# Attention pass: seven columns looked up instead of six, 0/1 rows made by ScalarE; softmax pass: five and four columns instead of four and four, 0/1 rows of five of seven classes made by ScalarE

## The diff under test

In the attention pass K becomes 7, looked up in groups of 2, 2, 2 and 1, and GpSimd fetches 9 columns instead of 10. The 0/1 rows are no longer made by VectorE: ScalarE makes all seven classes with a Square for each class and one Relu over all, which is 1 - (2(key - lane))^2 cut off at zero. The two halves share four columns of the buffer for the 0/1 rows, so ScalarE starts after the first two groups have been looked up. In the softmax pass K becomes 5 and 4 in the two halves, in three groups; VectorE still makes two classes, and ScalarE makes five. The diff, cut to its core:

```diff
+WIDE_LIT, EARLY = 5, 2
 ON_CHIP = {16: (10, 9), 32: (7, 7)}
 FIRST_GROUP = {16: 4, 32: 3}
 CLASSES = 4
@@ -1186,13 +1187,15 @@
...
     LABEL0, Z = 1 + C, C + 1
     SUMS, WIDE = LABELS + C, LABELS + 2 * C
-    K, G = 6, 3
+    K, G = 7, 4
+    MOST, EARLY_GROUPS = 2, 2
+    SHARED = EARLY_GROUPS * MOST
     GATHERED = B - K
-    ONE_HOTS = 1 + WIDE_CLASSES
-    FIRST_HELD = ONE_HOTS + 3
-    SECOND_MADE = ONE_HOTS + 2 + B + 1
+    FIRST_MADE, FIRST_HELD = 1, 4
+    SECOND_MADE = FIRST_HELD + B
     THIRD_MADE = SECOND_MADE + 6
-    SCORED = THIRD_MADE + 7
+    FOURTH_MADE = THIRD_MADE + 2
+    SCORED = THIRD_MADE + 9
...
         rank, key, slot = pair("a_rank", [P, B]), pair("a_key", [P, B]), pair("a_slot", [P, K])
         keys = pair("a_keys", [P, K * P], F16)
...
@@ -1237,8 +1241,12 @@
 
         def columns(h, g):
 
-            first = g * (K // G) if h else (g - 1) % G * (K // G)
-            return slice(first, first + K // G)
+            early = g < EARLY_GROUPS
+            first = g * MOST if h else K - SHARED + g * MOST if early else (g - EARLY_GROUPS) * MOST
+            return slice(first, min(first + MOST, K if h or early else K - SHARED))
...
@@ -1254,7 +1262,7 @@
 
             def next_keys(h, i):
 
-                sp.wait_ge(stepped, INIT + per * (2 * i + h - 1) + ONE_HOTS)
+                sp.wait_ge(lit.sem, lit.base + 2 * i + h + 1)
                 load_keys(h, 2 * i + h + 2)
 
...
+            def light(h, n, loads):
+
+                act.wait_ge(spread_keys[h], 16 * loads)
+                for q in range(WIDE_CLASSES):
+                    ins = nc.scalar.activation(one_lo[h][:, q, :], keys[h][:], ACT.Square, bias=sig["lane_bias"][:, q:q + 1], scale=2.0)
+                ins.then_inc(squared.sem, 1)
+                act.wait_ge(squared.sem, squared.base + n + 1)
+                nc.scalar.activation(one_lo[h][:], one_lo[h][:], ACT.Relu, bias=sig["ones"][:, 0:1], scale=-1.0).then_inc(lit.sem, 1)
+
...
             stage(0, 0)
+            light(0, 0, 1)
             with act.Fori(0, IT) as i:
                 for h in range(2):
...
                     stage(1 - h, (n + 1) * B)
+
+                    act.wait_ge(looked, G * n + EARLY_GROUPS)
+                    light(1 - h, n + 1, i + 1 + h)
 
                     act.wait_ge(gathered[h], 16 * GATHERED * (i + 1))
                     stage_index(h, (n + 2) * B)
...
@@ -1391,7 +1412,8 @@
                 for h in range(2):
                     n = 2 * i + h
 
-                    for g, free in enumerate((SECOND_MADE, THIRD_MADE)):
+                    pe.wait_ge(lit.sem, lit.base + n + 1)
+                    for g, free in enumerate((THIRD_MADE, FOURTH_MADE)):
                         pe.wait_ge(stepped, INIT + per * (n - 1) + free)
                         multiply(h, g)
 
@@ -1402,24 +1424,19 @@
                         ins = nc.tensor.matmul(flat(p_label[h][:, cut, :]), label[h][:], flat(w_labels[:, cut, :]), start=True, stop=True)
                     ins.then_inc(labelled, 1)
 
-                    pe.wait_ge(stepped, INIT + per * n + 1)
-                    multiply(h, 2)
+                    for g, free in enumerate((FIRST_MADE, SECOND_MADE)):
+                        pe.wait_ge(stepped, INIT + per * n + free)
+                        multiply(h, 2 + g)
...
                     pick(0)
 
-                    dve.wait_ge(spread_keys[1 - h], 16 * (i + 1 + h))
-                    one_hots(1 - h, step)
-                    assert done[0] == ONE_HOTS
                     one_slots(1 - h, step)
                     after(at=1)
...
                     after()
                     gather(2)
+                    pick(3)
+                    assert done[0] == FOURTH_MADE
+                    after()
+                    gather(3)
                     dve.wait_ge(gathered[h], 16 * GATHERED * (i + 1))
...
@@ -1679,14 +1702,16 @@
 
 
     S, W, Z = C + 1 + EDIM, C + 2 + EDIM, C + 1
-    KS = (4, 4)
+    KS = (5, 4)
     GATHERED = [B - K for K in KS]
-    FIRST = 2
-    GROUPS = [[slice(0, FIRST), slice(FIRST, K)] for K in KS]
-    MOST = [FIRST, max(KS) - FIRST]
-    FIRST_MADE, ONE_HOTS = 1, 1 + WIDE_CLASSES
-    SECOND_MADE = ONE_HOTS + 8
-    SCORED = SECOND_MADE + 8
+
+    GROUPS = [(slice(0, 2), slice(2, 4), slice(4, 5)), (slice(0, 2), slice(2, 3), slice(3, 4))]
+    G = 3
+    OWN = WIDE_CLASSES - WIDE_LIT
+    FIRST_MADE, ONE_HOTS = 1, 1 + OWN
+    SECOND_MADE = ONE_HOTS + 7
+    THIRD_MADE = SECOND_MADE + 3
+    SCORED = THIRD_MADE + 8
     MADE = SCORED + 1
     per = MADE + 4
...
@@ -1740,11 +1766,15 @@
                 of = edge["keys"][bass.ds(n * B, KS[h]), :].rearrange("k e -> (k e)").unsqueeze(0)
                 sp.dma_start(keys[h][:], of.broadcast_to([P, KS[h] * P])).then_inc(spread_keys[h], 16)
 
+            def renew(h, n):
+
+                sp.wait_ge(stepped, INIT + per * (n - 1) + ONE_HOTS)
+                sp.sem_inc(sig["rounds"].sem, 1)
+                sp.wait_ge(lit.sem, lit.base + n + 1)
+                load_keys(h, n + 2)
+
             def store(h, i):
                 n = 2 * i + h
-
-                sp.wait_ge(stepped, INIT + per * (n - 1) + ONE_HOTS)
-                load_keys(h, n + 2)
...
@@ -1789,16 +1822,30 @@
                 nc.scalar.activation(keep[h][:], edge["keep"][:, bass.ds(at, B)], ACT.Copy)
                 nc.scalar.activation(at_dst[h][:], edge["at_dst"][:, bass.ds(at, B)], ACT.Copy).then_inc(staged[h], 1)
 
+            def square(h, classes):
+                for q in classes:
+                    ins = nc.scalar.activation(one_lo[h][:, q, :], keys[h][:], ACT.Square, bias=sig["lane_bias"][:, q:q + 1], scale=2.0)
+                return ins
+
+            def light(h, n):
+                act.wait_ge(squared.sem, squared.base + n + 1)
+                nc.scalar.activation(one_lo[h][:, OWN:WIDE_CLASSES, :], one_lo[h][:, OWN:WIDE_CLASSES, :], ACT.Relu, bias=sig["ones"][:, 0:1], scale=-1.0).then_inc(lit.sem, 1)
+
...
             with act.Fori(0, IT) as i:
                 for h in range(2):
                     n = 2 * i + h
 
-                    act.wait_ge(gathered[h], 16 * GATHERED[h] * (i + 1))
-                    stage_index(h, (n + 2) * B)
+                    act.wait_ge(looked, G * (n + 2))
+                    act.wait_ge(spread_keys[h], 16 * (i + 2))
+                    square(h, range(OWN, OWN + EARLY))
 
                     act.wait_ge(stepped, INIT + per * n + SCORED)
                     nc.scalar.activation(p_factor, exps[h][:, 0:B], ACT.Exp)
@@ -1806,6 +1853,12 @@
                     act.wait_ge(activated, 2 * n + 1)
                     nc.scalar.activation(carried[:, :, 1:B], repeat(factor[h][:, B + 1:2 * B], S), ACT.Copy).then_inc(activated, 1)
 
+                    act.wait_ge(gathered[h], 16 * GATHERED[h] * (i + 1))
+                    stage_index(h, (n + 2) * B)
+
+                    square(h, range(OWN + EARLY, WIDE_CLASSES)).then_inc(squared.sem, 1)
+                    light(h, n + 2)
+
                     act.wait_ge(stepped, INIT + per * (n + 1))
...
 
+            pe.sem_inc(looked, G)
             with pe.Fori(0, IT) as i:
                 for h in range(2):
                     n = 2 * i + h
 
-                    pe.wait_ge(stepped, INIT + per * (n - 1) + ONE_HOTS)
+                    pe.wait_ge(lit.sem, lit.base + n + 1)
+                    pe.wait_ge(stepped, INIT + per * (n - 1) + SECOND_MADE)
                     multiply(h, 0)
+
+                    pe.wait_ge(stepped, INIT + per * (n - 1) + THIRD_MADE)
+                    multiply(h, 1)
 
                     pe.wait_ge(stepped, INIT + per * (n - 1) + MADE + 1)
                     pe.wait_ge(loaded[h], 16 * (B // PACK) * (i + 1))
@@ -1836,12 +1895,13 @@
                         ins = nc.tensor.transpose(flat(attr[h][:, g * PACK:(g + 1) * PACK, :]), attr_t[h][:, g, :], sig["ident"][:])
                     ins.then_inc(turned, 1)
 
-                    multiply(h, 1)
+                    pe.wait_ge(stepped, INIT + per * n + FIRST_MADE)
+                    multiply(h, 2)
...
         @block.vector
         def _(dve):
             def one_hots(h, step):
-                for q in range(WIDE_CLASSES):
+                for q in range(OWN):
                     step(nc.vector.tensor_scalar(one_lo[h][:, q, :], keys[h][:], sig["lanes"][:, q:q + 1], None, ALU.is_equal))
...
@@ -1867,18 +1927,19 @@
                         dve.wait_ge(stepped, INIT + per * n + (done[0] - back if at is None else at))
 
                     def pick(g):
-                        many = KS[h] - FIRST if g else FIRST
-                        slots = p_slots[g][:, 0:many, 0:Z * WIDE_CLASS].rearrange("p k (c s) -> p k c s", s=WIDE_CLASS)
+                        many = GROUPS[h][g].stop - GROUPS[h][g].start
+                        slots = p_slots[(h + g) % 2][:, 0:many, 0:Z * WIDE_CLASS].rearrange("p k (c s) -> p k c s", s=WIDE_CLASS)
```

(96 more changed lines are left out.)

## What the kernel has to compute

```python
# second layer: attention
node_feat = x[row] * x[col]
att = sigmoid(leaky_relu(node_feat @ attention_weight) + leaky_relu(ef @ edge_attention_weight))
wef, wnf, wsf = ef * att, x[col] * att, x[row] * att
# sums, means and maxima of these by row and by col, then one product
...
# fourth layer: softmax over the edges of each destination
z = x @ Wn
e = edge_attr @ We
score = leaky_relu((z @ att_src)[src] + (z @ att_dst)[dst] + e @ att_edge, 0.2)
alpha = softmax of score over the edges of one dst
out = segment_sum((z[src] + e) * alpha[:, None], dst) + x
```

## The kernel as it stood

| what | us |
|---|---|
| median of 3 executions | 13175.56 (13164.94 to 13176.28) |
| profiled execution: its own time | 13143.99 |
| profiled execution: span of the trace | 13141.1 |
| TensorE matmuls busy in the span | 9611.4 (73%) |
| VectorE busy | 10879.0 (83%) |
| ScalarE busy | 5677.8 (43%) |
| GpSimd busy | 8951.3 (68%) |
| attention, 5500 to 5900 us: PE, DVE, ACT, POOL busy of 400 | 278.35, 327.23, 159.75, 307.68 |
| softmax, 11500 to 11900 us: PE, DVE, ACT, POOL busy of 400 | 334.98, 369.75, 134.88, 306.15 |
| granted TensorE clock in those two stretches | 0.84, 0.95 |

### Its profile

How to read it: one execution, slowest core, us unless ns; L and a number is a source line. 1 busy time by engine, 2 the same in 40 slices (tenths; PEclk the granted TensorE clock), 3 DMA queues, 4 the chain that set the end, 5 groups by cost and what they waited for, 6 DMA issues and landing times. The chain is left out here.

```text
span 13141.1 us, 215767 instructions
## 1 busy us (share of the span) xinstructions
PE 9611.4 (73%) x59425; PEld 8161.8 (62%) x59425; DVE 10879.0 (83%) x23907; ACT 5677.8 (43%) x15747; POOL 8951.3 (68%) x9054
## 2 busy tenths in 40 slices
PE   5666667777757767676766454897997999588886
PEld 4555556666645555555555112897997999577775
DVE  8888878888858888888888897897896988599997
ACT  3444434444423333434333332675775555233332
POOL 6777757777757777777777201677776777577776
PEclk8888869999968888888888565998998999699997
DMA  3333323443423333333333775221221222133332
GB/s 91 87 87 87 90 68 117 122 122 120 124 59 103 101 97 101 103 96 103 96 102 95 256 272 186 49 59 45 58 58 45 56 56 56 29 83 86 87 87 67
DMA packets 627763, 1250.19 MB, mean 95 GB/s; under 512 B 201329, under 2 KB 380982, under 8 KB 577122
## 3 DMA queue, kind: packets, MB, share of 16 engines
q1 hardware_dynamic: 322624, 922.04, 20.3%
q0 software_dynamic: 290752, 265.79, 11.3%
q10 hardware_dynamic: 14337, 61.82, 1.3%
HBM read 482.46 MB, written 768.08 MB: 95 GB/s over the span
## 5 line engine op out<-in xcount | busy, mean ns | idle before, releaser
L1059 PE MATMUL p_slots<-part,one_lo 128*128 128x208 f32 (+1 forms) x20384 | 2729.0, 296 | 178.3 <-ACT one_lo L1026 128.5
L1059 PEld LDWEIGHTS p_slots<-part,one_lo 128*128 128x128 f32 x20384 | 2690.3, 191 | 217.1 <-ACT one_lo L1026 129.4
L1005 POOL DMA_INDIRECT rows<-gcn_table,index x2156 | 2129.2, 988 | 803.9 <-issue 573.1
L1386 PE MATMUL a_p_slots<-att_part,a_one_lo 128*128 128x456 f32 x8232 | 2007.3, 408 | 588.5 <-DVE y L1449 505.1
L1386 PEld LDWEIGHTS a_p_slots<-att_part,a_one_lo 128*128 128x128 f32 x8232 | 1740.3, 214 | 958.5 <-DVE y L1449 684.5
L1317 POOL DMA_INDIRECT sent<-a_out_rows,a_place x1568 | 1587.4, 1012 | 494.8 <-issue 474.8
L623 PE MATMUL p_slots<-x_part,key_lo 128*128 128x448 f32 x6916 | 1652.0, 393 | 114.7 <-DVE scratch L752 78.3
L557 POOL DMA_INDIRECT msg<-x_rows,index x1372 | 1309.4, 954 | 509.0 <-issue 447.1
L557 POOL DMA_INDIRECT msg<-h_rows,index x1274 | 1233.2, 968 | 510.2 <-issue 386.9
L623 PEld LDWEIGHTS p_slots<-x_part,key_lo 128*128 128x128 f32 x6916 | 1379.3, 206 | 231.7 <-DVE scratch L752 95.3
L789 DVE SCALAR_TENSOR_TENSOR run<-run,keep,msg 128x129 f32<-128x129 f32 (+1 forms) x3136 | 1115.6, 356 | 398.3 <-ACT msg L592 293.9
(11 more groups left out here) (481 smaller groups left out, 18339.4 us busy)
## 6 DMA issues: line engine op xcount, KB each, us to landing
running_dst<-a_run SPq DMA_DIRECT2D x98, 1600.0 KB
running_src<-s_run SPq DMA_DIRECT2D x98, 1600.0 KB
running<-run SPq DMA_DIRECT2D x98, 1032.0 KB
running<-run SPq DMA_DIRECT2D x98, 1024.0 KB
running<-y SPq DMA_DIRECT2D x98, 656.0 KB
s_rows<-sent ACTq DMA_DIRECT2D x98, 584.0 KB, 7.0
begun_x<-zeros SPq DMA_DIRECT2D x98, 512.0 KB
a_xdst<-begun_x SPq DMA_DIRECT2D x98, 512.0 KB
```

Of the source, the lines that this page charges most:

```text
L1005: pool.indirect_dma_start(out=rows[h][:, KS[h] + k, :], out_offset=None, in_=table, in_offset=offsets(index[h][:, k:k + 1])).then_inc(gath ...
L1059: ins = nc.tensor.matmul(to, one_lo[h][:, q, e:e + P], flat(part[:, q, :, :]), start=q == 0 and part_no == 0, stop=q == CLASSES - 1 and pa ...
L1386: ins = nc.tensor.matmul(to[:, k, 0:WIDE_COLUMNS], one_lo[h][:, q, e:e + P], part[:, q, :], start=q == 0 and part_no == 0, stop=q == WIDE_ ...
```

## Expected

It took GpSimd's back-to-back indirect DMAs as the bound in both passes; nearly all of attention's 129 us plus half of softmax's 63 us, about 155 us saved, gave 13,020 us, range 12,955 to 13,110.

## On the chip

Change in run time: -2.0%.

The kernel after takes 12905.24 us, the median of 8 runs (12882.0 to 12934.44), against 13160.87 us for 8 runs of the kernel before (13145.27 to 13187.15): 256 us less, a ratio of 0.9803 with a 95% interval of 0.979 to 0.9816. The profiled execution took 12899.58 us, with a span of 12897.9 us.

The account below looks back on a forecast made before the run.

Parts of the forecast that it names:

- GpSimd sets the pace: Both passes: GpSimd issues indirect DMAs back to back, 1.32 us each in attention and 1.29 us in softmax.
- At most 192 us, since 98 + 49 DMAs of 1.3 us go away: Both passes: one DMA less per attention half, 129 us, and per second softmax half, 63 us; at most 192 us.
- Softmax gives only half of its 63 us, since TensorE is nearly full at 0.229 us a matmul: Softmax: TensorE goes to 63 matmuls, 14.4 us plus transposes, in a 14.9 us half, so half of 63 us is expected.
- Attention gives nearly all of its 129 us: Attention pass: one DMA less in each of 98 halves, at 1.32 us, gives nearly all of 129 us.
- ScalarE's 13 us fit: Attention: seven Squares and a long Relu add about 13 us beside ScalarE's existing 13 us in a 33 us half.
- VectorE's comparisons in softmax cost more than the extra group: Softmax: VectorE loses five of seven comparisons at 0.48 us each, more than the extra group costs.

## Afterwards

### Why the prediction was wrong in size and right in direction

The main cause of the 256 us: both passes go at the pace of GpSimd's indirect DMAs, the change issues fewer of them, and those that are left take less time, because fewer are held up by an instruction that VectorE is running. In softmax the comparisons that held them are mostly gone from VectorE; in attention a product that holds up a gather now runs earlier, so that the DMA behind it meets only its end. A half is 16 columns of 128 edges, and a pass has 98. In attention a half went from 34.08 to 32.26 us, in softmax from 15.54 to 14.52 us, 178 and 99 us over 98 halves. With the 0/1 rows on ScalarE alone and the DMAs as many as before, the kernel took 13046.72 us against 13150.58; with the fewer DMAs alone and the 0/1 rows on VectorE, 13089.07 us. The two gains, 104 and 62 us, add up to 90 us less than the change gave, since in softmax the fewer DMAs alone made a half 0.61 us longer, while on top of ScalarE's rows they made it 0.45 us shorter (14.97 to 14.52 us).

Point by point:

- *GpSimd sets the pace.* Right. Its gaps are still "issue" after the change, and with fewer DMAs alone the attention half fell by 1.24 us, one DMA.
- *At most 192 us, since 98 + 49 DMAs of 1.3 us go away.* This step failed. It took the price of a DMA as fixed, but 1.32 and 1.29 us were means that held stalls. A DMA that meets nothing takes 0.945 us and 0.30 us of issue, 1.25 us from start to start, so the DMAs gone are worth 98 x (1.25 + 0.62) = 183 us. The other part is hold-ups that vanished, the time that a DMA takes beyond 0.945 us. In softmax, from 11500 to 12700 us, the DMAs started 1297 ns apart on average and now 1268; with the 0/1 rows on ScalarE and still 12 DMAs they started 1252 ns apart, and the half was already 0.57 us shorter. Above 1249 ns, the interval of unhindered DMAs, that is (1297 - 1249) x 12 - (1268 - 1249) x 11.5 = 0.36 us a half, 35 us. In attention one gather DMA in a half was held by a product of VectorE for 0.68 us on average, and is now held for 0.22 us: 98 x 0.46 = 45 us. The three make 263 of the 277 us that the two passes gave. The 16 DMAs that send the results of an attention half out, 1012 ns in the mean before and 1006 after, add some 9 us; the rest was not traced further. All this is read from one profiled execution of each kernel, in which the other stages together were some 34 us longer after than before.
- *Softmax gives only half of its 63 us, since TensorE is nearly full at 0.229 us a matmul.* Wrong. The granted clock went from 0.94 to 1.00 as TensorE's busy time went from 333 to 375 of 400 us; a matmul took 0.216 us, 63 of them 13.6 us in a half of 14.5 us. Softmax gave 99 us.
- *Attention gives nearly all of its 129 us.* Too low by 49 us: it gave 178, for the hold-ups.
- *ScalarE's 13 us fit.* Right: seven Squares of 1.05 us and a Relu of 5.53 us, 12.9 us in a 32 us half, and VectorE still waits 7 us in a half for gathered rows.
- *VectorE's comparisons in softmax cost more than the extra group.* Right, and it decides: with all seven comparisons left on VectorE and five and four columns, the softmax half took 16.15 us, longer than before.

Attention's extra gain does not come from the comparisons as such: the 310 DMAs that began under one in the kernel before, from 4200 to 6900 us, took 0.96 us in the median. Their removal moved the product earlier among the DMAs (in the median a DMA started 0.33 us into it before, 0.84 us after, 1.03 us with the 0/1 rows on ScalarE alone and 0.45 us with the fewer DMAs alone), and that is what shortened the hold-up: when the product of the kernel after was pushed back with 0.6 us of small sums, on an engine with 7 us to spare, the hold-up went back to 0.71 us and the kernel to 12950.15 us. That part of the gain is a matter of where the product happens to fall, not of the change's idea, and any later edit of VectorE's order can lose it or win more.

### What to carry to other kernels

Where an engine issues work back to back, look at the spread of its instructions' lengths before multiplying their mean: the shortest one is the price, and what lay above it here had its cause on another engine, where a change could remove it. A saved piece of work on an engine with time to spare can still pay, if it stood in the way of the engine that sets the pace. And slack is no licence to move things: 0.6 us of work added to VectorE, which waited 7 us in each half, cost 0.5 us in each half here.

### What the runs showed of the hardware

An indirect DMA that GpSimd issues while VectorE runs a long multiplication of two SBUF operands (128x1024 fp32, 1.22 us) is not done until 0.81 or 0.82 us after that instruction ends: it took 1.70 us in the kernel before, 1.19 us after, and 1.83 us with the product pushed back by small sums, against 0.945 us for a free one. One that has already started when the multiplication begins is not held: the DMA ahead of the 1.19 us one started at 5522.25 us, 0.43 us before the product, and took 0.96 us.

Comparisons of fp16 keys with a lane, 128x512, held gathers in softmax: the 116 that began under one from 11700 to 12600 us in the kernel before took 1.04 to 1.29 us. The 128x768 comparisons of attention did not hold the sends that began under them (median 0.96 us); why the two differ stays open. What still holds the sends, the DMAs that carry attention's results out, is VectorE's running step over 128x72 and 128x128 elements (`a_run`): from 4200 to 6900 us in the kernel before 313 of 1259 sends took over 1.05 us, 294 of them begun under it, and after still 289 of 1329, 283 of them so. The change leaves that untouched.

The Trainium skill, "SBUF — State Buffer", section "Who interferes with whom", says that VectorE and GpSimd share a pair of SBUF ports, that an instruction which takes the pair blocks the other engine until it ends, that tensor_scalar can take the pair in its 2-port modes, and that ScalarE waits on nobody; the traces agree with the blocking (0.945 against 1.70 us) and with the move to ScalarE (991 to 948 ns for the mean DMA of softmax, with ScalarE's rows and the columns of before), but not for the comparisons of attention (0.96 us). The same section reports a probe in which tensor_tensor did not stall a DMA; here a tensor_tensor with both operands in SBUF did, by up to 0.89 us in those shown (1.83 less 0.945 us), and the measurement decides. That section also says that a VectorE instruction with two SBUF inputs contends with a GpSimd instruction that reads SBUF, which fits the product, if the reading of the DMA's offsets from SBUF counts as such; the ports themselves no run here can show.
